# Graph network on one core: mixing and attention products by single graphs on parts of the TensorE array, compact probabilities, x halves moved by DMA, and an order for each kind of slot

## The chip, the core and the metric

The kernel runs on one core of a Trainium2 chip. Its time is device microseconds for one launch; lower is better. Three runs gave a median of 1462.35 us (1462.16 to 1462.95). One further execution was profiled; it took 1463.45 us.

## What is computed

The input x is 128 graphs of 64 nodes with 256 features, adj their 0/1 adjacency. Three layers of this come first (l = 0, 1, 2), then one graph attention layer, each part with residuals and layer norms:

```python
si = x @ attn_w[l, :d]; sj = x @ attn_w[l, d:]
scores = leaky(si[:, :, None] + sj[:, None, :] + attn_b[l])
attn = softmax(where(adj + eye > 0, scores, -inf), axis=-1)
h = layernorm(x + einsum('bij,bjd->bid', attn, x), g1[l], beta1[l])      # mixing
x = layernorm(h + gelu(h @ W1[l] + b1[l]) @ W2[l] + b2[l], g2[l], beta2[l])
...
u = _layernorm(x_in + x)
Wh = u @ W; e = where(adj > 0, leaky(s_i + s_j), -9e15)
attention = softmax(e, axis=1)
out = _layernorm(u + leaky(einsum('bij,bjf->bif', attention, Wh)))
```

W1 is 256 x 1024 and W2 1024 x 256. All of it is fp32; the large products are split into high and low halves.

## The kernel before, in words

**Tiles.** A tile is 128 partitions holding two graphs of 64 nodes; four tiles (T = 4), that is 8 graphs, make a group. There are 16 groups, each passes three layers, so there are 48 jobs; `layer_of` and `buf_of` say which layer and which of four x buffers a job has. A round is 12 jobs: four groups, layer by layer.

**Slots.** The program is one list per engine, written slot by slot (`Slot`, line 51). In slot q the hidden and output products of job q run (`mlp`), beside the norm after job q - 1 (`norm`), the mixing of job q + 1 (`mix`), the softmax of job q + 2 (`score`) and the score products of job q + 3 (`pair`). A group that has finished its third layer passes the attention layer in the following slots: sum with the input (`gat_sum`), norm of u (`gat_stats`), softmax (`gat_soft`), the two products (`gat_wh`), final sum, norm and store (`gat_out`). After the last job five tail slots finish the last four groups. Each engine goes through its steps strictly in the order in which they stand; semaphores order the engines among each other.

**TensorE** (from line 696; the order of a slot is at 906 to 928). `first_half(m)` (`mlp1`, lines 703 to 715) makes block m of 128 hidden features, six products of 512 columns (L712, L713, L714), into one of two PSUM banks; it needs `gl_ready` of block m - 2, the low half that VectorE subtracts (L988; L996 for the next job's first block), and block 0 needs `htl_ready`, the low half of the turned rows (L1211). `second_half(m)` (L722, L724, L726) adds block m to the output, twelve products of 256 columns. `probs_turn` (L848) turns four 128 x 128 blocks of probabilities, in which each pair of graphs stands block by block on a diagonal with zeros beside; `mixing` (L863) multiplies each with the tile of x, four fp32 products over the full array, into `big`. `z_turn` (L875) turns the normalised rows. `pair_spread` (L887, L891) and `gat_pairs` (L796, L797) make the score sums. `au` (L779) multiplies u by the attention block, eight fp32 products with 128 moving columns; `wu` (L818) multiplies the result by W.

**VectorE** (from 931): sums after the output products (`mlp_sum`, L1037), statistics of norms (L958), `gl_part` (L988), the identity added to the turned probabilities (`probs_out`, L1197, 512 columns), softmax steps, scores (L974), and the maximum of the leaky step of the attention layer (`gat_leaky`, L1079). **ScalarE**: gelus (L539, L540), norms (L547), the turned rows (L636, L638), exponentials, and the scaled copy for the leaky step (L587). **POOL**: deviations of norms (L373), the row gains of h (L482, L484), sums of u (L471) and of the output (`out_sum`, L463), and the probabilities: `rsel` (L421), an 8-column helper with a zero for the other graph, then `pw` (L427), 512 columns; `grsel` and `gpw` (L390, L396) are the same for the attention layer. **SP** issues all DMAs (L329 adj, L338 u, L344 adj turned, L348 store), in one queue, with waits between them.

Of the kernel before, what the change touches and what calls it, by code (L numbers as in the profile page):

```python
# [47 lines left out]
class Slot:  # L48
# [6 lines left out]
    def __init__(self, q, jobs):  # L55
# [15 lines left out]
        def gat(step):  # L71
# [12 lines left out]
        self.gat_out = gat(5)  # L84
        self.fresh = self.pair if self.pair is not None and layer_of(self.pair) == 0 else None


def graph_net_kernel(nc, x, adj, attn_w, attn_b, W1, b1, W2, b2, g1, beta1, g2, beta2, gat_W, gat_a, out):
# [15 lines left out]
    with ExitStack() as ctx:  # L104
# [6 lines left out]
        def sem(name):  # L111
# [39 lines left out]
        pw = sb("pw", [P, T, P])  # L151
        pt = sb("pt", [P, T, P])
# [4 lines left out]
        rsel = sb("rsel", [P, T, per_tile])  # L157
# [21 lines left out]
        gpw = sb("gpw", [P, T, P])  # L179
# [4 lines left out]
        grsel = sb("grsel", [P, T, per_tile])  # L184
# [14 lines left out]
        big_t = big[:, :].rearrange("p (t d) -> p t d", t=T)  # L199
# [8 lines left out]
            half_inverse probs_done probs_turned  # L208
# [3 lines left out]
            gmax_done gshifted gexp_done gsums_done gsum_inverse ghalf_inverse gprobs  # L212
            au_done ut_ready gmix_done gmix_scaled gmix_leaky out_added""".split()
        S = {n: sem(n) for n in names}
        x_in = [sem(f"x_in{i}") for i in range(BUFS)]
        x0_in = sem("x0_in")
        w_in = [sem(f"w_in{i}") for i in range(2)]
# [45 lines left out]
        def _(sp_eng):  # L263
# [4 lines left out]
            def load_x(g):  # L268
                sp_eng.dma_start(xb[:, g % BUFS], x_g[g]).then_inc(x_in[g % BUFS], 16)

# [50 lines left out]
            for j in slots:  # L321
# [4 lines left out]
                if j.fresh:  # L326

                    sp_eng.wait_ge(S["mask_edges"], upto_gat(j.fresh - 1 if j.fresh % ROUND else j.fresh - ROUND + 3))
                    sp_eng.dma_start(adj_a[:], adj_g[group_of(j.fresh)]).then_inc(S["adj_a_in"], 16)  # L329
                if q in (-2, -1):  # L330
# [3 lines left out]
                if j.gat_in is not None:  # L334
                    b = buf_of(j.gat_in)

                    sp_eng.wait_ge(out_in[b], 16 * (q // ROUND + 1))
                    sp_eng.dma_start(u[:, b], x_g[group_of(j.gat_in)]).then_inc(u_in[b], 16)  # L338
# [6 lines left out]
                if j.gat_out is not None:  # L345
                    b = buf_of(j.gat_out)
                    sp_eng.wait_ge(normed["out"], upto_gat(j.gat_out))
                    sp_eng.dma_start(out_g[group_of(j.gat_out)], u[:, b]).then_inc(out_in[b], 16)  # L348

            for o_sem in out_in:  # L350

                sp_eng.wait_ge(o_sem, 16 * (groups // BUFS + 1))
# [3 lines left out]
        def _(pool):  # L356
# [24 lines left out]
            for j in slots:  # L381
                def gat_probabilities(n):
# [4 lines left out]
                    if group_of(n) >= 1:  # L387
                        pool.wait_ge(S["gprobs"], upto_gat(n) - 1)
                    own_half = same_graph[:].rearrange("p (o a j) -> p o a j", o=1, a=per_tile)[:, :, :, 0]
                    pool.tensor_tensor(grsel[:, :, :], own_half.broadcast_to([P, T, per_tile]),  # L390
                                       gri[:].rearrange("p (t o) -> p t o", o=1).broadcast_to([P, T, per_tile]),
                                       ALU.mult).then_inc(S["ghalf_inverse"], 1)
                    pool.wait_ge(S["ghalf_inverse"], upto_gat(n))
                    if group_of(n) >= 1:
                        pool.wait_ge(S["au_done"], upto_gat(n, KD) - KD)
                    pool.tensor_tensor(  # L396
                        gpw[:, :, :].rearrange("p t (a j) -> p t a j", a=per_tile),
                        gex[:, :, :].rearrange("p t (o j) -> p t o j", o=1).broadcast_to([P, T, per_tile, nodes]),
                        grsel[:, :, :].rearrange("p t (a o) -> p t a o", o=1).broadcast_to([P, T, per_tile, nodes]),
                        ALU.mult).then_inc(S["gprobs"], 1)  # L400
# [12 lines left out]
                def probabilities():  # L413
# [4 lines left out]
                    if j.score >= 1:  # L418
                        pool.wait_ge(S["probs_done"], upto(j.score - 1))
                    own_half = same_graph[:].rearrange("p (o a j) -> p o a j", o=1, a=per_tile)[:, :, :, 0]  # L420
                    pool.tensor_tensor(rsel[:, :, :], own_half.broadcast_to([P, T, per_tile]),  # L421
                                       ri[:].rearrange("p (t o) -> p t o", o=1).broadcast_to([P, T, per_tile]),
                                       ALU.mult).then_inc(S["half_inverse"], 1)
                    pool.wait_ge(S["half_inverse"], upto(j.score))
                    if j.score >= 1:
                        pool.wait_ge(S["probs_turned"], upto(j.score - 1))
                    pool.tensor_tensor(  # L427
                        pw[:, :, :].rearrange("p t (a j) -> p t a j", a=per_tile),
                        ex[:, :, :].rearrange("p t (o j) -> p t o j", o=1).broadcast_to([P, T, per_tile, nodes]),
                        rsel[:, :, :].rearrange("p t (a o) -> p t a o", o=1).broadcast_to([P, T, per_tile, nodes]),  # L430
                        ALU.mult).then_inc(S["probs_done"], 1)
# [26 lines left out]
                def out_sum():  # L458
# [4 lines left out]
                    pool.tensor_tensor(u[:, b], u[:, b], gat_room(j.gat_out), ALU.add).then_inc(S["out_added"], 1)  # L463
# [38 lines left out]
                if j.tail:  # L502
                    gat_columns(j.gat_soft)
                    mlp_deviation()
# [797 lines left out]
```

## Time and profile before

| | us |
|---|---|
| median of three runs | 1462.35 |
| the profiled execution | 1463.45 |
| its span, first to last instruction | 1461.7 |
| TensorE busy | 1379.6 |
| VectorE busy | 1175.4 |
| ScalarE busy | 1046.1 |
| POOL busy | 718.4 |
| mean granted TensorE clock, share of full | 0.989 |

The profile is one execution. TensorE (PE in the rows) has two streams, products and weight loads (PEld). Products are pipelined: the duration of one is longer than the step to the next one's start, so time is counted from start to start. A group of instructions is given as line, engine, operation, output<-inputs and count, then busy us, mean ns of one, and the engine's idle time just before them with what ended it. DVE is VectorE, ACT ScalarE, SPq the queue of SP. `128*128` ahead of a product is the part of the array that it uses.

### The profile page before, as it was taken

The numbers are of one execution on the slowest core, as the hardware profiler recorded it, in microseconds if no ns is written. First come the engines' busy times: TensorE is split into PE (matmuls) and PEld (weight loads), VectorE is DVE, ScalarE is ACT, GpSimd is POOL, SyncE is SP. The second block draws the span as 40 slices with busy tenths as digits, with TensorE's granted clock in tenths as the row PEclk, the third lists the DMA queues.
The fourth block names the chain that finished last, engine by engine and source line by source line (L and its number), as shares of the span: only waits on it lengthen the run. The fifth ranks groups of instructions, "written<-read, shape, count | busy, mean of one in ns | idle before, by whom it ended". The sixth has DMA issues, their size and how long they took to land. (4 is left out here: it accounts for less than half of the span.)

```text
span 1461.7 us, 25231 instructions
## 1 busy us (share of the span) xinstructions
PE 1379.6 (94%) x8629; PEld 1227.8 (84%) x8629; DVE 1175.4 (80%) x3477; ACT 1046.1 (72%) x1703; POOL 718.4 (49%) x634
## 2 busy tenths in 40 slices
PE   3999999999999999999999999999999999999964
PEld 2788899888989898887888989898898988889853
DVE  5888777788797887879888797888979788796785
ACT  3688677786687777767777687776767777786644
POOL 1443544546543554455545443655455445445544
PEclk9999999999999999999999999999999999999998
DMA  7201000011000000111100000001100000020001
GB/s 248 62 30 33 1 1 1 1 48 40 15 19 1 16 4 1 52 33 47 37 1 19 1 19 2 30 23 47 52 19 19 1 1 19 1 62 1 29 10 60
DMA packets 47981, 40.57 MB, mean 28 GB/s; under 512 B 18120, under 2 KB 46060, under 8 KB 47852
## 3 DMA queue, kind: packets, MB, share of 16 engines
q1 hardware_dynamic: 47852, 38.95, 8.7%
q8 instruction: 68, 1.11, 0.3%
q14 instruction: 61, 0.50, 0.1%
HBM read 30.56 MB, written 8.39 MB: 27 GB/s over the span
## 5 line engine op out<-in xcount | busy, mean ns | idle before, releaser
L539 ACT ACTIVATE gh<-hid,cols 128x512 fp32r<-128x512 f32 x384 | 265.3, 691 | 312.8 <-PE hid L714 309.7
L722 PE MATMUL ff<-w2h,gh 128*128 128x256 f32 x1536 | 453.4, 295 | 0.0
L726 PE MATMUL ff<-w2h,gl 128*128 128x256 f32 x1536 | 434.9, 283 | 0.0
L724 PE MATMUL ff<-w2l,gh 128*128 128x256 f32 x1536 | 433.1, 282 | 0.0
L712 PE MATMUL hid<-hth,w1h 128*128 128x512 f32 x768 | 314.1, 409 | 29.6 <-DVE htl L1211 11.8
L988 DVE TENSOR_TENSOR gl<-hid,gh 128x512 fp32r<-128x512 f32 x336 | 229.4, 685 | 118.1 <-ACT hid L540 113.2
L714 PE MATMUL hid<-hth,w1l 128*128 128x512 f32 x768 | 304.2, 396 | 0.0
L713 PE MATMUL hid<-htl,w1h 128*128 128x512 f32 x768 | 303.7, 395 | 0.0
L722 PEld LDWEIGHTS ff<-w2h,gh 128*128 128x128 f32 x1536 | 290.1, 189 | 7.8
L724 PEld LDWEIGHTS ff<-w2l,gh 128*128 128x128 f32 x1536 | 289.9, 189 | 7.2
L726 PEld LDWEIGHTS ff<-w2h,gl 128*128 128x128 f32 x1536 | 289.3, 188 | 0.0
L540 ACT ACTIVATE hid<-hid,cols 128x512 f32<-128x512 f32 x384 | 251.9, 656 | 0.0
L712 PEld LDWEIGHTS hid<-hth,w1h 128*128 128x128 f32 x768 | 145.3, 189 | 72.5 <-DVE gl L988 16.9
L421 POOL TENSOR_TENSOR rsel<-same_graph,ri 128x8 f32<-128x8 f32 x48 | 9.7, 203 | 377.2 <-DVE ri L1191 377.2
L714 PEld LDWEIGHTS hid<-hth,w1l 128*128 128x128 f32 x768 | 145.2, 189 | 33.5
L713 PEld LDWEIGHTS hid<-htl,w1h 128*128 128x128 f32 x768 | 145.7, 190 | 20.5
L547 ACT ACTIVATE xb<-xb,nb_mlp,rd_mlp 128x256 f32<-128x256 f32 x192 | 99.9, 591 | 32.0 <-POOL nb_mlp L375 29.7
L484 POOL TENSOR_TENSOR xb<-xb,hb_row 128x1024 f32<-128x1024 f32 x48 | 115.4, 2404 | 3.8
L482 POOL TENSOR_TENSOR xb<-xb,g_row 128x1024 f32<-128x1024 f32 x48 | 115.7, 2410 | 0.1
L547 ACT ACTIVATE xb<-big,nb_mix,rd_mix 128x256 f32<-128x256 f32 x192 | 92.7, 571 | 7.5 <-POOL nb_mix L375 6.5
L863 PE MATMUL big<-xb,pt 128*128 128x256 f32 x384 | 92.5, 384 | 0.8 <-DVE pt L1197 0.8
L456 POOL TENSOR_TENSOR xb<-xb,be_row 128x1024 f32<-128x1024 f32 x32 | 77.1, 2409 | 25.1 <-DVE xb L1052 24.6
(118 smaller groups left out, 2360.9 us busy)
## 6 DMA issues: line engine op xcount, KB each, us to landing
u<-in_x_dram SPq DMA_DIRECT2D x16, 512.0 KB, 4.4
out_dram<-u SPq DMA_DIRECT2D x16, 512.0 KB, 2.9
xb<-in_x_dram SPq DMA_DIRECT2D x15, 512.0 KB, 3.8
u<-in_L_gnn_W_dram SPq DMA_DIRECT2D x3, 1024.0 KB, 5.9
wh<-in_L_gnn_W_dram SPq DMA_DIRECT2D x3, 1024.0 KB, 6.0
adj_a<-in_adj_dram SPq DMA_DIRECT2D x16, 128.0 KB, 2.6
adj_t<-in_adj_dram SPq DMA_DIRECT2D x16, 128.0 KB, 2.3
g_row<-in_L_gnn_g_dram SPq DMA_DIRECT2D x2, 384.0 KB, 9.2
```

The lines of the kernel that those rows point to most:

```text
L482: pool.tensor_tensor(xb[:, b], xb[:, b], row_of(g1_row, j.mix), ALU.mult).then_inc(S["h_scaled"], 1)
L484: pool.tensor_tensor(xb[:, b], xb[:, b], row_of(hb_row, j.mix), ALU.add).then_inc(S["h_ready"], 1)
L539: act.activation(gh[:, m % 4], hid[:, m % 2], ACT.Gelu, bias=cols[:, c:c + 1])
L540: act.activation(hid[:, m % 2], hid[:, m % 2], ACT.Gelu, bias=cols[:, c:c + 1]).then_inc(S["gelu_done"], 1)
L547: a = act.activation(y[:, t], (y if src is None else src)[:, t], ACT.Identity, bias=nb[name][:, t:t + 1], scale=rd[name][:, t:t + 1])
L712: pe.matmul(hid[:, m % 2], w1h[:, l, k, f], hth[:, b, k], start=(k == 0), stop=False)
L713: pe.matmul(hid[:, m % 2], w1h[:, l, k, f], htl[:, b, k], start=False, stop=False)
L714: a = pe.matmul(hid[:, m % 2], w1l[:, l, k, f], hth[:, b, k], start=False, stop=(k == KD - 1))
L722: pe.matmul(ff[:, t], gh[:, m % 4, n], w2h[:, l, m], start=(m == 0 and t % 2 == 0), stop=False, skip_group_check=True)
L724: pe.matmul(ff[:, t], gh[:, m % 4, n], w2l[:, l, m], start=False, stop=False, skip_group_check=True)
L726: a = pe.matmul(ff[:, t], gl[:, m % 4, n], w2h[:, l, m], start=False, stop=(m == M - 1), skip_group_check=True)
L988: dve.tensor_tensor(gl[:, m % 4], hid[:, m % 2], gh[:, m % 4].bitcast(F32), ALU.subtract).then_inc(S["gl_ready"], 1)
```

## The change

- **Compact probabilities.** `pw` and `gpw` hold 64 columns a tile, not 128; `rsel` and `grsel` are gone. Two tiles' probabilities are turned together: two turns for each job, not four. `probs_out` adds the identity on 256 columns.
- **Mixing by single graphs.** Eight products of 64 rows by 64 columns of the array, 256 moving columns each, not four over the full array. After the turn the probabilities of tile t lie on the partitions `rows_of(t)`, and a product needs x on the same partitions; for half of the graphs it isn't there, so a DMA writes those halves of x to `xs` (two transfers of 128 KB for each job). The products of odd and even tiles write different PSUM banks.
- **Attention product by single graphs.** Sixteen products of 64 rows by 128 columns of the array with 64 moving columns, not eight with 128; ScalarE copies the result once all are done.
- **Leaky step** of the attention layer: one ScalarE activation (Prelu) for each half, in place of a scaled copy and a maximum by VectorE. In the tail the final sum is made by VectorE in halves, and the last four stores go in halves.
- **Orders.** The final sum, norm and store of a group come one slot later (except for the last round), so that steps `stats`, `soft` + out and `project` fall into three successive slots. Each slot has a kind (`kind_of`), and each engine has its own order for each kind and for each tail slot.

```diff
-            for n in range(q - step - 2 * BUFS, q - step + 1):
+            for n in range(q - step - more - 2 * BUFS, q - step + 1):
-                    held = 2 * buf_of(n) if n + ROUND < jobs else 0
+                    held = 2 * buf_of(n) + more if n + ROUND < jobs else 0
-        self.gat_out = gat(5)
+        self.gat_out = gat(5, 1)
+        self.kind = self.kind_of(jobs)
...
+            def load_swapped(n):
+                b = buf_of(n)
+                if n == 0:
+                    sp_eng.wait_ge(x0_in, 16 * T)
+                elif layer_of(n) == 0:
+                    sp_eng.wait_ge(x_in[b], 16 * (n // ROUND + (1 if b else 0)))
+                else:
+                    sp_eng.wait_ge(S["x_ready"], upto(n - BUFS))
+                if n >= 2:
+                    sp_eng.wait_ge(S["mix_done"], upto(n - 2, T * per_tile))
+                for s in range(2):
+                    sp_eng.dma_start(xs[rows_of(s), n % 2], xb[rows_of(1 - s), b, s::2]).then_inc(xs_in[n % 2], 16)
...
+                if q >= -1:
+                    load_swapped(j.score)
...
-                    pool.tensor_tensor(rsel[:, :, :], own_half.broadcast_to([P, T, per_tile]), ...
-                    pool.tensor_tensor(
-                        pw[:, :, :].rearrange("p t (a j) -> p t a j", a=per_tile),
-                        ex[:, :, :].rearrange("p t (o j) -> p t o j", o=1).broadcast_to([P, T, per_tile, nodes]), ...
+                    pool.tensor_tensor(pw[:, :, :], ex[:, :, :], ri[:].rearrange("p (t o) -> p t o", o=1).broadcast_to(
+                        [P, T, nodes]), ALU.mult).then_inc(S["probs_done"], 1)
...
-                        act.activation(w[:, 2 * h:2 * h + 2], wh_banks(j)[:, 2 * h:2 * h + 2], ACT.Copy,
-                                       scale=SLOPE).then_inc(S["gmix_scaled"], 1)
+                        act.activation(w[:, 2 * h:2 * h + 2], wh_banks(j)[:, 2 * h:2 * h + 2], ACT.Prelu,
+                                       alpha=SLOPE).then_inc(S["gmix_leaky"], 1)
...
-                            a = pe.matmul(big_k[:, k, t * P:(t + 1) * P], u[:, b, t, k * P:(k + 1) * P], gpw[:, t],
-                                          start=True, stop=True)
-                        a.then_inc(S["au_done"], 1)
+                            for a in range(per_tile):
+                                i = rows_of(a)
+                                o = pe.matmul(big_u[:, a, k, t], u[i, b, t, k * P:(k + 1) * P], gpw[i, t], start=True,
+                                              stop=True)
+                                if k == KD - 1 and t == T - 1:
+                                    o.then_inc(S["au_done"], 1)
...
-                    for t in range(T):
-                        a = pe.transpose(turn[:, t], pw[:, t], ident[:])
+                    for c in range(T // 2):
+                        a = pe.transpose(turn[:, c], pw[:, 2 * c:2 * c + 2].rearrange("p t n -> p (t n)"), ident[:])
...
+                    pe.wait_ge(xs_in[j.mix % 2], 16 * 2 * (j.mix // 2 + 1))
                     for t in range(T):
-                        a = pe.matmul(big_t[:, t], pt[:, t], xb[:, b, t], start=True, stop=True)
+                        i = rows_of(t)
+                        for a in range(per_tile):
+                            y = xb[i, b, t] if a == t % 2 else xs[i, j.mix % 2, t // 2]
+                            pe.matmul(big_s[rows_of(a), t % 2, t // 2], pt[i, t // 2, a * nodes:(a + 1) * nodes], y,
+                                      start=True, stop=True).then_inc(S["mix_done"], 1)
```

TensorE's order in a slot before, and in the new kind "plain":

```
before: first 1, au, first 2, probs_turn, second 0, first 3, mixing, second 1, first 4, second 2,
        pair_spread, first 5, first 6, z_turn, gat_pairs, second 3, first 7, wu, second 4,
        next_half, second 5, last_half
plain:  first 1, probs_turn, first 2, mixing, first 3, second 0, second 1, first 4, second 2,
        first 5, first 6, z_turn, pair_spread, second 3, first 7, second 4, second 5,
        next_half, last_half
```

VectorE's in "plain": probs_out, gl 1, mlp_statistics, gl 2, gl 3, mix_statistics, new_mask, gl 4, x_gain, gl 5, low_rows 0, softmax_shift, gl 6, low_rows 1, gl 7, scores, softmax_sums, next_first. In the slot ahead of job 0, `pair_spread` stands before `z_turn`, and in the very first one the scores before the mask. In the first tail slots the statistics of the last u stand first, and in the third the final sum and statistics of an earlier group stand before the last group's softmax shift.

## Rows read from the trace of the kernel before

**Rows 1.** The page: busy us, share of the span, instructions of TensorE.
```profile
PE 1379.6 (94%) x8629; PEld 1227.8 (84%) x8629; DVE 1175.4 (80%) x3477; ACT 1046.1 (72%) x1703; POOL 718.4 (49%) x634
```
**Rows 2.** Busy time by stretch: stretch, its us, busy of each engine, granted clock, DMA.
```profile
34.80:66.50 31.70, 28.41 (x168) 24.32 (x167) 26.73 (x69) 23.07 (x33) 10.09 (x10) 0.95 0.24 74
66.50:1351.40 1284.90, 1262.64 (x7978) 1128.58 (x7977) 1051.01 (x3083) 953.68 (x1551) 647.47 (x559) 1.00 0.07 20
1351.40:1380.60 29.20, 27.46 (x167) 24.41 (x166) 21.01 (x67) 20.27 (x36) 18.02 (x14) 0.94 0.00 1
1380.60:1405.20 24.60, 23.72 (x160) 21.29 (x160) 18.48 (x52) 14.83 (x25) 9.12 (x9) 1.00 0.15 49
1405.20:1461.70 56.50, 26.23 (x133) 21.64 (x132) 39.56 (x143) 23.80 (x47) 28.54 (x29) 0.82 0.13 42
```
**Rows 3.** Groups by line, TensorE's products, 66.5 to 1351.4 us.
```profile
L712 PE MATMUL hid<-hth,w1h 128*128 128x512 f32 x721 | 293.8, 408 | 22.3 <-DVE htl L1211 9.6 <-DVE gl L996 7.7 <-DVE gl L988 4.7
```
**Rows 4.** Groups by line, TensorE's weight loads, 66.5 to 1351.4 us.
```profile
L712 PEld LDWEIGHTS hid<-hth,w1h 128*128 128x128 f32 x721 | 136.0, 189 | 61.1 <-DVE gl L996 12.9 <-DVE htl L1211 12.8 <-DVE gl L988 12.0
...
L779 PEld LDWEIGHTS big<-gpw,u 128*128 128x128 f32 x192 | 23.3, 192 | 1.0
...
L796 PEld LDWEIGHTS side<-eye_b,m 128*128 128x128 bf16 x48 | 3.0, 98 | 0.1
```
**Rows 5.** Busy time by stretch: three successive slots in the middle.
```profile
504.80:591.20 86.40, 85.17 (x541) 76.14 (x540) 70.84 (x215) 64.70 (x108) 42.39 (x38) 1.00 0.03 9
```
**Rows 6.** Timeline of TensorE (start us, us, operation, xcount): turns and mixing.
```profile
743.59 0.60 PE L848 MATMUL side<-ident,pw 128*128 128x128 f32 x4
743.95 0.37 PE L722 MATMUL ff<-w2h,gh 128*128 128x256 f32 x1
744.15 0.28 PE L724 MATMUL ff<-w2l,gh 128*128 128x256 f32 x1
744.27 0.28 PE L726 MATMUL ff<-w2h,gl 128*128 128x256 f32 x1
...
746.85 1.89 PE L863 MATMUL big<-xb,pt 128*128 128x256 f32 x8
748.39 0.47 PE L722 MATMUL ff<-w2h,gh 128*128 128x256 f32 x1
748.70 0.28 PE L724 MATMUL ff<-w2l,gh 128*128 128x256 f32 x1
```
**Rows 7.** Timeline of TensorE: the attention product.
```profile
710.82 1.95 PE L779 MATMUL big<-gpw,u 128*128 128x128 f32 x16
712.52 0.47 PE L712 MATMUL hid<-hth,w1h 128*128 128x512 f32 x1
712.84 0.39 PE L713 MATMUL hid<-htl,w1h 128*128 128x512 f32 x1
```
**Rows 8.** Timeline of TensorE: four bf16 products of 64 moving columns.
```profile
521.72 0.28 PE L796 MATMUL side<-eye_b,m 128*128 128x64 bf16 x4
521.84 0.68 PE L797 MATMUL side<-gsj,same_graph 128*128 128x256 f32 x2
```
**Rows 9.** Timeline of TensorE: a typical wait between two slots.
```profile
585.44 0.50 PE L712 MATMUL hid<-hth,w1h 128*128 128x512 f32 x1 [0.77 <-DVE htl L1211]
```
**Rows 10.** Groups by line of the whole span: VectorE, then POOL.
```profile
L1197 DVE TENSOR_TENSOR pt<-side,ident 128x512 f32<-128x512 f32 x48 | 32.9, 686 | 27.1 <-PE side L848 27.1
...
L427 POOL TENSOR_TENSOR pw<-ex,rsel 128x512 f32<-128x512 f32 x48 | 50.1, 1044 | 3.8
```
**Rows 11.** The page's DMA issues: xcount, KB each, us to landing.
```profile
adj_a<-in_adj_dram SPq DMA_DIRECT2D x16, 128.0 KB, 2.6
```
**Rows 12.** Timeline of TensorE: the first hidden product of job 0.
```profile
33.31 0.51 PE L712 MATMUL hid<-hth,w1h 128*128 128x512 f32 x1 [1.75 <-DVE htl L1211]
```
**Rows 13.** Timeline of VectorE and of POOL in the tail.
```profile
1423.81 1.40 DVE L958 BATCH_NORM_STATS2 st_u<-u 128x6 f32<-128x256 f32 x4
...
1450.19 2.35 POOL L463 TENSOR_TENSOR u<-u,wh 128x1024 f32<-128x1024 f32 x1
```

More of the change, by code:

```diff
@@ L83, in __init__, with kind_of @@
         self.gat_wh = gat(4)
-        self.gat_out = gat(5)
+        self.gat_out = gat(5, 1)
+        self.kind = self.kind_of(jobs)
         self.fresh = self.pair if self.pair is not None and layer_of(self.pair) == 0 else None
+    def kind_of(self, jobs):
+        if self.q < BUFS:
+            return "first"
+        if self.q >= jobs - 2:
+            return "last" if self.q == jobs - 1 else "last but one"
+        if self.gat_wh is not None:
+            return "project"
+        if self.gat_soft is not None:
+            return "soft"
+        return "stats" if self.gat_stats is not None else "plain"
 def graph_net_kernel(nc, x, adj, attn_w, attn_b, W1, b1, W2, b2, g1, beta1, g2, beta2, gat_W, gat_a, out):
@@ L216, in graph_net_kernel @@
         x0_in = sem("x0_in")
+        xs_in = [sem(f"xs_in{i}") for i in range(2)]
         w_in = [sem(f"w_in{i}") for i in range(2)]
@@ L575, in out_norm, with gat_leaky @@
                         return
-                    normalise("out", u[:, buf_of(n)], upto_gat(n))
-                def gat_scaled():
+                    normalise("out", u[:, buf_of(n)], upto_gat(n), half=S["out_half"] if n + ROUND >= jobs else None)
+                def gat_leaky():
                     if j.gat_wh is None:
@@ L666, in _ @@
                 if j.q == -1:
+                    mix_norm()
                     split_high()
+                    turned_rows(0)
+                    exps()
+                    turned_rows(1)
+                    next_gelu()
+                    continue
+                if j.kind == "first":
+                    gelus(1)
+                    gelus(2)
+                    split_high()
+                    gelus(3)
+                    mlp_norm()
+                    gelus(4)
                     mix_norm()
+                    gelus(5)
+                    gelus(6)
@@ L901, in _ @@
                     mixing()
+                    pair_spread()
+                    z_turn()
+                    next_half()
+                    continue
+                if j.kind == "first":
+                    first_half(1)
+                    probs_turn()
+                    first_half(2)
+                    mixing()
+                    second_half(0)
+                    first_half(3)
+                    second_half(1)
+                    first_half(4)
+                    pair_spread()
+                    second_half(2)
+                    first_half(5)
+                    first_half(6)
+                    z_turn()
+                    second_half(3)
+                    wa_turn()
+                    first_half(7)
+                    second_half(4)
+                    second_half(5)
+                    next_half()
+                    last_half(6)
+                elif j.kind == "plain":
+                    first_half(1)
+                    probs_turn()
+                    first_half(2)
+                    mixing()
+                    first_half(3)
+                    second_half(0)
+                    second_half(1)
+                    first_half(4)
+                    second_half(2)
+                    first_half(5)
+                    first_half(6)
@@ L963, in statistics @@
                 a.then_inc(mean_done[name], 1)
+                if name in ("u", "out") and count > 1:
+                    dve.wait_ge(nb_ready[name], count - 1)
                 dve.wait_ge(mean_done[name], count)
```

703 lines of the change are left out of this document (527 added, 176 removed).

## Prediction, made before the changed kernel ran

> **What bounds the kernel.** I read the shares of the engines first, then busy time by stretch, then TensorE's groups, then single stretches of its timeline. TensorE is busy 94% of the span [rows 1]. The span falls in four parts [rows 2]. Ahead of 34.8 us there is the start. From 66.5 to 1351.4 us, 1284.9 us for 45 steady slots, TensorE idles 22.3 us only, at full clock (1.00, the 2.4 GHz level). The two last slots and the tail follow; in the tail, 56.5 us, TensorE works 26.2 us at a granted clock of 0.82 and no engine is full. So the middle is a sum of TensorE pitches and the tail a chain of dependences. In the middle all of TensorE's idle time stands before the first product of a hidden block (L712), ended by VectorE in 32 waits [rows 3]; the weight loads of the same line, which begin earlier and so are not hidden by the pipeline's end, waited 37.7 us for it [rows 4]. Real waits are thus between 22 and 38 us. VectorE is the next engine: 70.8 of 86.4 us in three typical slots [rows 5]; ScalarE has 64.7. A change pays here if it takes pitches from TensorE or removes these waits.
>
> How one operation is priced: from its start to the next one's start, and the following pair of starts is compared with the usual pitch. Mixing (L863) starts at 746.85, the next product at 748.39, and that one's own successor comes 0.31 us later (748.70 by the pitch of 0.12, drawn out by 0.19): 1.73 us in all, or 8 records of 0.215 us for 4 products, two records each [rows 6]. The probability turns (L848), 743.59 to 743.95, with a successor 0.20 instead of 0.12 us later (744.15, 744.27), are 4 records of 0.108 [rows 6]. The attention product (L779) is 710.82 to 712.52 plus 0.1: 16 records of 0.112 [rows 7]. There is no discount at the switch between the number types, and no charge.
>
> **Turns.** Two instead of four per job: 2 x 0.108 x 48 = **-10.4 us**, straight from TensorE's line.
>
> **Mixing on quarters of the array.** 4 products become 8, each 64 rows by 64 columns of the array, with the same 256 moving columns: 16 records instead of 8. If nothing overlaps, a record keeps 0.215 and the block is 3.44 us; if four quarters always work together it is 16 x 0.054 = 0.86 us. I take 0.108. The two records of one product use the same quarter, so the second has to follow the first at 0.215; records start in the order written, so the next product can only start beside that second record. Two quarters work at a time, 16 x 0.108 = 1.73 us, what it costs now. Around the block the array must change its division; the nearest row is the end of a record that the pipeline hides: L724 lasts 0.28 us and its successor starts 0.12 later, so 0.16 to 0.17 per emptying [rows 6]. Bounds 0 and 2 x 0.17; I take one: +0.17 x 48 = **+8 us**. The Trainium skill, "TensorEngine Tiling (Array Packing)", Key Properties, says that a change of tiling mode drains the engine; that speaks against the change, and at two drains for each block my sum would be 8 us higher.
>
> **Attention product by graphs.** 8 products with 128 columns become 16 with 64, on two row halves, weights still 128 columns wide: 32 records. Bounds: 0.03 us a record, the pitch at which L796 streams 64 columns (four records from 521.72 to 521.84) [rows 8], gives 0.9 us; 0.112, if the weight load sets L779's pitch today, gives 3.6. The load of L779 lasts 192 ns against 98 for L796, so at least 0.09 us of it is loading [rows 4]. Two halves that load beside each other give 0.056 a record, 1.8 us, as now. I take that, plus 0.17 for the switch: 16 x 0.17 = **+3 us**.
>
> **Orders for each kind of slot.** The other engines' lists change with TensorE's. A typical wait is the 0.77 us before L712 at 585.44 for the low half of the hidden block [rows 9]; their sum is in [rows 3, 4]. The new orders put two output blocks (1.43 us each) between a hidden block and the one that needs its buffer, place mixing early and space the attention work over three slot kinds, by moving the final sum and store one slot later. Of 22 to 38 us, I take **-18 us** in the middle; bounds -30 and +5, since a list that is wrong by one VectorE block (0.7 us, as L1197) costs that in each slot of its kind. What comes late next is the low half of the hidden block, VectorE's. Relief there: the probability sum (L1197, 686 ns) halves, -0.34 x 48, and the leaky maximum leaves VectorE; POOL's product (L427, 1044 ns) halves too and its 8-column helper goes [rows 10]. Their worth is zero while TensorE bounds; without that cover a VectorE at 82% (70.8 of 86.4) would be nearer to the bound. ScalarE's leaky step is one instruction for one.
>
> **Moved halves of x.** Two DMAs of 128 KB for each job, 12 MB more. A transfer of 128 KB lands in about 2.6 us [rows 11]. They are issued a slot, some 26 us, before mixing reads them. On SP's queue they stand behind the store and the load of u, which wait for the final norm and for the store's landing; behind them wait load_x and adj_t. That a wait of SP, at most the rest of one slot, uses up a whole slot is not seen: 0 us, and what it costs when it fails is a stall of a few us in 16 slots.
>
> **Start, last slots, tail.** At the start the chain to the first hidden product at 33.31 [rows 12] loses the scores' wait behind the mask, the POOL helper, half a turn and half a sum, some 2.5 us, but the pairs of job 1 now stand before the turn of z on TensorE and cost 2 of it back; slot 0 idles 3.3 us of its 31.7 [rows 2], part of which goes, since job 1's softmax is earlier: **-3 us**, bounds 0 and -6. Slots 46 and 47 idle 2.6 us [rows 2]: **-2**. In the tail the statistics of the last u started at 1423.81 with no idle time before them, so VectorE itself was late: it ran another job's scores and edges first, some 4 us, which now come later. The final sum was one POOL operation of 2.35 us at 1450.19 [rows 13]; it becomes two of VectorE (0.69 each, the shape of L1197 [rows 10]), the first of them hidden; the store goes in halves. Against that, VectorE does the final statistics of job 45 ahead of job 47's shift, which gives back some 3 of these 4. Sum 1.1 + 0.6 (POOL product) + 1.7 (final sum) + 1 (first half of the statistics) + 0.5 (store) = **-5**, bounds -9 and +2.
>
> **Sum.** -10.4 + 8 + 3 - 18 - 3 - 2 - 5 = -27. Span 1461.7 becomes 1434.7; the profiled execution took 1463.45, 1.75 more than its span, so 1436.4, and it was 1.1 above the median of the runs, 1462.35. Forecast **1436 us**.
>
> **Rivals.**
> 1. *Four quarters at once.* The second record of a product doesn't hold the next one back. Mixing 0.86 + 0.17 instead of 1.73, -0.70 x 48 = -34; the attention product 0.9 + 0.17, -12. In place of the +11 above, -46: 1436 - 57 = 1379. VectorE and ScalarE then have less cover and I give half of the 18 us back: **1389 us**. For it: only the quarter's own load and stream are tied. Against: records start in order in every row. The Trainium skill, "TensorE: Matmul & The Clock Gate", Part 3, reports 16 small tiles at 10.6 times the speed of one after another, which is this rival, and in the same place that products keep strict order, which is my forecast's step; no row here has a divided array.
> 2. *No overlap.* A quarter's record takes 0.215 after the other, since each stream has its own way from memory that may be shared. Mixing is 3.44 + 0.17, +1.88 x 48 = +90, the attention product 3.6 + 0.17, +31: 1436 - 11 + 121 = **1546 us**. If only the two row halves overlap, three of eight second records are hidden, 2.8 us, +1.24 x 48 = +60, near 1490. This decides for slower as soon as the two blocks cost over 38 us more than now, which is a mean mixing record above 0.155 us. For it: nothing in the trace shows two records at once.
> 3. *Weights bound the attention product.* Mixing as forecast, but L779's 0.112 is its weight load and stays: +1.8 x 16 = +29, **1465 us**, slower by a little. For it: the load's 192 ns [rows 4].
> 4. *The orders don't do it.* A list stalls as often as before: 1436 + 18 = 1454, inside the forecast's own range.
>
> **Chances.** Forecast 0.50, own range 1418 to 1460 (stall bounds -30 to +5 us and the switches' bounds). Rival 1: 0.22. Rival 2, with its half form: 0.17. Rival 3: 0.11. Range: down to rival 1's 1385 and up to the half form of rival 2, 1492, which leaves out about 0.17. A measurement here can tell about 0.2%, 3 us, from no change. Faster: 0.48 + 0.22 = 0.70 less some of 4, **0.68**; same **0.05**; slower **0.27**.
>
> **What would show it.** Steps right: mixing's block of 16 records, start to next start, near 1.7 to 2.1 us; the attention block near 1.8 to 2.1; turns 0.22; plain slots near 26.1 us; TensorE's idle time before L712 in the middle under 10 us; last output product to end shorter by 5. Wrong: starts within a mixing block four at a time at 0.86 in all (rival 1), or 0.215 apart (rival 2); the attention block at 3.6 (rival 3); TensorE idle before mixing, ended by a DMA of xs. Most of the risk is one quantity, the pitch on a divided array, which nothing before shows.

## The result and the profile after

| | before | after |
|---|---|---|
| median of the runs, us | 1462.26 (1462.01 to 1462.95, 4 runs) | 1400.93 (1400.07 to 1407.15, 4 runs) |
| profiled execution; its span, us | 1463.45; 1461.7 | 1401.27; 1399.5 |

The ratio is 0.9589, 95% interval 0.9561 to 0.9617: 61 us less, where 26 were forecast. The time lies inside the range of 1385 to 1492, but outside the forecast's own, 1418 to 1460.

TensorE's share has risen to 96% and it issues 544 instructions more, in 38 us less busy time (the page of after; its rows answer to [rows 1], [rows 10] and [rows 11], in this order):

```profile
PE 1341.9 (96%) x9173; PEld 1163.4 (83%) x9173; DVE 1102.3 (79%) x3453; ACT 1042.6 (75%) x1703; POOL 667.1 (48%) x566
...
L456 POOL TENSOR_TENSOR pw<-ex,ri 128x256 f32<-128x256 f32 x48 | 29.6, 618 | 280.3 <-DVE ri L1507 280.3
...
xs<-xb SPq DMA_DIRECT2D x96, 128.0 KB, 2.4
```

Busy time by stretch of after, as in [rows 2] (stretch, its us, busy of TensorE, weight loads, VectorE, ScalarE and POOL, granted clock, DMA share, GB/s): slot 0, the 45 steady slots, slots 46 and 47, the tail.

```profile
34.90:61.80 26.90, 26.52 (x175) 22.86 (x174) 23.02 (x67) 20.32 (x30) 7.69 (x6) 0.98 0.36 104
61.80:1295.60 1233.80, 1227.82 (x8439) 1068.45 (x8438) 982.00 (x3059) 952.21 (x1551) 609.64 (x503) 1.00 0.11 30
1295.60:1320.50 24.90, 24.90 (x172) 21.92 (x171) 17.17 (x60) 18.02 (x32) 11.03 (x11) 1.00 0.01 2
1320.50:1344.90 24.40, 22.43 (x146) 19.88 (x145) 19.46 (x60) 16.22 (x28) 12.87 (x11) 1.00 0.16 49
1344.90:1399.50 54.60, 30.23 (x213) 24.10 (x211) 38.27 (x143) 24.07 (x47) 17.30 (x22) 0.80 0.14 44
```

The edges of these stretches don't stand at the same places as in [rows 2], so the comparison goes from product to product: a slot runs from the first product of its second hidden block to that of the next slot, and the tail begins at the last output product.

| part, us | before | after | measured | forecast |
|---|---|---|---|---|
| start, to slot 0 | 34.82 | 34.94 | +0.1 | -3 with slot 0 |
| slot 0 | 31.72 | 26.84 | -4.9 | |
| slots 1 to 45 | 1284.83 | 1233.83 | **-51.0** | -17 |
| slots 46 and 47 | 52.08 | 49.27 | -2.8 | -2 |
| tail | 58.22 | 54.61 | -3.6 | -5 |

(The -17 are the sum's -10.4 + 8 + 3 - 18, counted there over all 48 jobs and 16 groups; the steady slots hold 45 and 12 of them.) The parts at both ends are less sure than the steady slots. Three runs below leave the tail as in after (`same_quarter_next`, `two_quarters`, `no_xs`) and each took 52.9 us in it, 1.7 less than the profiled execution of after, while the start took 34.4, 37.4 and 34.5 us. The steady slots of `no_xs` are within 0.2 us of after's. The surprise lies in the steady slots alone, where TensorE idles 6.0 us (1233.80 - 1227.82) against 22.3 [rows 2, 3]. TensorE's groups there, in after (line, names, shapes, count, busy us, mean ns, idle ahead and what ended it):

```profile
L904 PE MATMUL ff<-w2h,gh 128*128 128x256 f32 x1440 | 415.4, 288 | 4.8 <-DVE gl L1302 4.8
...
L894 PE MATMUL hid<-hth,w1h 128*128 128x512 f32 x720 | 296.6, 412 | 1.0 <-DVE htl L1529 1.0
...
L1052 PE MATMUL big<-xb,pt 64*64 64x256 f32 x360 | 49.2, 389 | 0.0
L1052 PE MATMUL big<-xs,pt 64*64 64x256 f32 x360 | 48.6, 389 | 0.0
...
L963 PE MATMUL big<-gpw,u 64*128 64x64 f32 x384 | 24.0, 275 | 0.0
L1033 PE MATMUL side<-ident,pw 128*128 128x128 f32 x90 | 17.8, 278 | 0.0
```

The wait ahead of the first hidden product, 22.3 us before, is 1.0; what idle time is left stands ahead of output products (L904). Busy times are no price where records overlap: 97.8 us are written down for the mixing's 720 records, but the timeline shows what they cost. One mixing block of after, between two hidden blocks (start us, us, operation, xcount):

```profile
656.27 0.39 PE L896 MATMUL hid<-hth,w1l 128*128 128x512 f32 x1
656.59 0.43 PE L1052 MATMUL big<-xb,pt 64*64 64x256 f32 x1
656.60 0.43 PE L1052 MATMUL big<-xs,pt 64*64 64x256 f32 x2
656.61 0.62 PE L1052 MATMUL big<-xb,pt 64*64 64x256 f32 x2
656.86 0.38 PE L1052 MATMUL big<-xs,pt 64*64 64x256 f32 x2
656.88 0.57 PE L1052 MATMUL big<-xb,pt 64*64 64x256 f32 x2
657.08 0.38 PE L1052 MATMUL big<-xs,pt 64*64 64x256 f32 x2
657.09 0.57 PE L1052 MATMUL big<-xb,pt 64*64 64x256 f32 x2
657.30 0.38 PE L1052 MATMUL big<-xs,pt 64*64 64x256 f32 x2
657.31 0.38 PE L1052 MATMUL big<-xb,pt 64*64 64x256 f32 x1
657.62 0.50 PE L894 MATMUL hid<-hth,w1h 128*128 128x512 f32 x1
657.95 0.39 PE L895 MATMUL hid<-htl,w1h 128*128 128x512 f32 x1
```

Sixteen records start in four steps, at 656.59, 656.86, 657.07 and 657.29, four within 0.02 us. (The timeline joins neighbours of one name into a row, so the first record of a step can stand at the end of an x2 row that began in the step before.) All four quarters work at once. The second and third steps take 0.2155 us each, what one record cost on the full array (0.215), so the eight products are priced at 4 x 0.2155 = 0.86 us. The rest is the switch: the product ahead (656.27) keeps 0.32 us to its successor and the one behind (657.62) 0.335, where the usual pitch of a hidden product is 0.23; the first step takes 0.27 and the last 0.32. With start to start from 656.27 to 657.95 less two usual pitches, the block is 1.22 us, 0.36 of it for going to quarters and back. Before it was 1.73 [rows 6].

The attention block and the two turns behind it, in after's timeline:

```profile
1018.22 0.40 PE L896 MATMUL hid<-hth,w1l 128*128 128x512 f32 x1
1018.55 2.00 PE L963 MATMUL big<-gpw,u 64*128 64x64 f32 x32
1020.48 0.44 PE L1033 MATMUL side<-ident,pw 128*128 128x128 f32 x2
1020.68 0.36 PE L904 MATMUL ff<-w2h,gh 128*128 128x256 f32 x1
```

32 records start in 16 pairs, 0.112 us from pair to pair; together with the switch the block takes about 2.1 us against 1.79 [rows 7]. The turns take 0.22 against 0.44. So of the -51.0 in the steady slots, mixing is -0.50 x 45 = -22.6, the turns -9.9, the attention blocks +0.3 x 12 = +4, and -22 remain for the waits: 16 of them are visible as idle time (22.3 against 6.0), the other 6 were not traced further. A plain slot shows it without waits: 26.17 before, 25.45 after, and -0.72 is -0.50 - 0.22.

TensorE waits four times for over 0.5 us in the steady slots of after, 5.8 us in all; three of them, from its timeline:

```profile
649.03 0.39 PE L904 MATMUL ff<-w2h,gh 128*128 128x256 f32 x1 [1.94 <-DVE gl L1302]
675.06 0.50 PE L894 MATMUL hid<-hth,w1h 128*128 128x512 f32 x1 [0.96 <-DVE htl L1529]
985.77 0.39 PE L904 MATMUL ff<-w2h,gh 128*128 128x256 f32 x1 [1.93 <-DVE gl L1302]
```

In the tail VectorE's last statistics of u and the last final sum answer to [rows 13]:

```profile
1360.66 1.37 DVE L1270 BATCH_NORM_STATS2 st_u<-u 128x6 f32<-128x256 f32 x4
...
1390.51 0.69 DVE L1394 TENSOR_TENSOR u<-u,wh 128x512 f32<-128x512 f32 x1 [0.97 <-ACT wh L673]
```

Counted from the last output product (1344.89; 1403.48 before), the statistics start at 15.8 instead of 20.3 us, and the sum ends at 46.3 instead of 49.1. VectorE's detour is gone, and 4.5 us of it arrive at the statistics. That only 2.8 are left at the sum belongs to this one execution: in `same_quarter_next`, `two_quarters` and `no_xs`, with the same tail, the statistics start at 15.8 too, but the sum ends at 44.6, 4.5 before the 49.1. In the stretch between, 20 to 40 us behind the last output product, the granted clock was 0.83 in after and 1.00 in these three; before had 0.90.

### The profile page after: what moved, and what is told of

It reads as the page before. It is cut to its first block and busy times, and to the rows that moved or that the text cites. A ratio compares the mean times of both kernels' runs of the same rounds, so it can differ in the third digit from the quotient of the medians.

```text
span 1399.5 us, 26354 instructions
## 1 busy us (share of the span) xinstructions
PE 1341.9 (96%) x9173; PEld 1163.4 (83%) x9173; DVE 1102.3 (79%) x3453; ACT 1042.6 (75%) x1703; POOL 667.1 (48%) x566
## 5 line engine op out<-in xcount | busy, mean ns | idle before, releaser
L904 PE MATMUL ff<-w2h,gh 128*128 128x256 f32 x1536 | 443.3, 289 | 6.4 <-DVE gl L1302 6.3
L904 PEld LDWEIGHTS ff<-w2h,gh 128*128 128x128 f32 x1536 | 290.2, 189 | 26.4 <-DVE gl L1302 16.5
L1302 DVE TENSOR_TENSOR gl<-hid,gh 128x512 fp32r<-128x512 f32 x336 | 228.1, 685 | 73.0 <-ACT hid L624 71.6
L456 POOL TENSOR_TENSOR pw<-ex,ri 128x256 f32<-128x256 f32 x48 | 29.6, 618 | 280.3 <-DVE ri L1507 280.3
L1529 DVE TENSOR_TENSOR htl<-big,hth 128x512 fp32r<-128x512 f32 x96 | 64.8, 685 | 68.5 <-ACT big L724 68.4
```

The source lines that it names most:

```text
L904: pe.matmul(ff[:, t], gh[:, m % 4, n], w2h[:, l, m], start=(m == 0 and t % 2 == 0), stop=False, skip_group_check=True)
L1302: dve.tensor_tensor(gl[:, m % 4], hid[:, m % 2], gh[:, m % 4].bitcast(F32), ALU.subtract).then_inc(S["gl_ready"], 1)
```

## Experiments

Two questions. First, what does a product on a quarter cost, and does its place in the written order matter? My step (the second record of a product holds the next product back) stands against rival 1 (a quarter waits for itself only). Second, how did the waits go? One view is that products and orders are separate gains that add up (A in the expectations); its rival is that they don't add, since one changes the other's waits (B). For the pitch, C is that a quarter waits for itself only, and D that the written order binds. Runs of before beside them had medians of 1463.73, 1463.48 and 1462.72 us. Where a run has a ratio, it is to these. A run with one time has no interval, and its plain slots are compared, which repeat within 0.01 us.

### The pitch on quarters

**Same quarter next.** All products are kept, but the two of a quarter are written one behind the other.

```diff
-for t in range(T):
-    i = rows_of(t)
-    for a in range(per_tile):
+for s in range(2):
+    i = rows_of(s)
+    for a in range(per_tile):
+        for c in range(T // 2):
```

> The eight products of mixing in another order: the two that use the same quarter of the array stand next to each other. Theory C (each quarter works off its own products, and the engine looks past one that has to wait): starts stay four at a time, block 1.23 us, time 1401 us. Theory D (records start in one fixed sequence that only happened to alternate between quarters): a product waits for its neighbour on the same quarter, 13 of 16 records 0.215 us apart, block near 2.8 + 0.36 us, time 1401 + 48 x 1.9 = 1492 us; if only the second product waits and quarters overlap by halves, 1.7 + 0.36 us, 1441 us.

Measured: 1401.21 us, plain slots 25.48, a block of 1.248 us. The first two steps of a block in its timeline:

```profile
657.48 0.43 PE L1053 MATMUL big<-xb,pt 64*64 64x256 f32 x1
657.50 0.44 PE L1053 MATMUL big<-xs,pt 64*64 64x256 f32 x2
657.52 0.60 PE L1053 MATMUL big<-xb,pt 64*64 64x256 f32 x2
657.76 0.39 PE L1053 MATMUL big<-xs,pt 64*64 64x256 f32 x2
```

In written order the products read xb, xb, xs, xs, xs, xs, xb, xb; the starts go xb, xs, xs, xb. The first product of each quarter starts ahead of the second product of the first quarter, although that was written before them. The written order between quarters doesn't bind; it costs 0.02 us a block. The Trainium skill, "TensorE: Matmul & The Clock Gate", Part 3, says that products start and end in program order without reordering; these rows don't agree with it for starts on different quarters, and here the measurement decides.

**Two quarters.** All sixteen records use rows 0 to 63 of the array, so only the two column halves are left. (Odd tiles are computed from the wrong rows: the output isn't the reference's.)

```diff
-i = rows_of(t)
+i = rows_of(0)
```

> All eight products of mixing use rows 0 to 63 of the array, alternating between the two column halves; what is multiplied is x and the probabilities of the lower partitions only, so the mixing of the output differs. Theory C: two quarters work at a time, 8 starts of 0.215 us, block 1.72 + 0.36 us, time 1401 + 48 x 0.86 = 1442 us. If column halves of one row half can't work together: 3.44 + 0.36 us, 1525 us. Two quarters at a time was the form in which I had forecast the changed mixing.

Measured: 1438.31 us, a block of 2.078 us, plain slots 26.33, idle 6.1 us in the steady slots.

```profile
675.48 0.40 PE L896 MATMUL hid<-hth,w1l 128*128 128x512 f32 x1
675.81 1.95 PE L1051 MATMUL big<-xb,pt 64*64 64x256 f32 x16
677.68 0.50 PE L894 MATMUL hid<-hth,w1h 128*128 128x512 f32 x1
678.02 0.39 PE L895 MATMUL hid<-htl,w1h 128*128 128x512 f32 x1
```

Eight steps of 0.2155 and again 0.354 for the switch. This is the form that the forecast had given to the whole mixing, and it costs 1438 us. That this lies 2 us from the forecast is in part luck: its switch is 9 us dearer than forecast in 48 jobs, and its waits shrank by some 26 us in the steady slots (1268.7 against 1284.8, with +16 for mixing, -10 for the turns and +4 for attention) instead of 18. With two and with four quarters the pitch is 0.2155 divided by the quarters at work, and that one quantity carries 37 us.

**Split mixing.** The block is cut in two, with one hidden or output block between the halves.

```diff
-mixing()
+mixing(0)
 first_half(3)
+mixing(1)
```

> Mixing in two halves of four products with the next hidden or output block between them, in every slot but the first ones: one more change of the array's division and back per job. If a change there and back costs the 0.36 us that the trace of the changed kernel shows as the block's time beyond 4 x 0.217: +17 us, 1418 us. If it costs the 0.17 us of my forecast: +8, 1409 us. If the 0.36 is a cost of the first loads only and hidden in shorter blocks: 1401 us. Later mixing may add some waits in single kinds of slot.

Measured: 1445.35 us. A half block is 0.795 us, 2 x 0.795 - 1.225 = **0.365 us for the second switch**, and a plain slot is 25.79, 0.34 more than after. So the switch is paid each time, 16 us here. The other 28 us were in none of the expected times. They are waits (waits view, steady slots: us in total, times, longest):

```profile
PE ff L904 <- DVE gl L1308: 12.4, 12, 2.1
PE hid L894 <- DVE gl L1308: 12.0, 15, 1.2
```

Mixing ends later, VectorE waits for it (57.0 us ahead of its statistics in the steady slots, 14.2 in after), and the low halves behind them in its list come later too. The slots of kind `stats` went from 25.7 to 27.3 us, those of `project` from 30.9 to 32.4. An order written for each kind has no slack there.

**Attention product on the full array; on quarters.** Twice the same product in another form, all else as after.

```diff
 full_au:
-o = pe.matmul(big_u[:, a, k, t], u[i, b, t, k * P:(k + 1) * P], gpw[i, t], ...)
+a = pe.matmul(big_k[:, k, t * P:(t + 1) * P], u[:, b, t, k * P:(k + 1) * P], gpw[:, t], ...)
 (with the block-diagonal gpw and its two POOL steps)
 quarter_au:
+for c in range(2):
+    f = k * P + c * nodes
+    o = pe.matmul(big_u[rows_of(c), a, k, t], u[i, b, t, f:f + nodes], gpw[i, t], ...)
```

> The changed kernel with the attention product alone back on the full array (8 products of 128 moving columns, block-diagonal gpw made by POOL in two steps). By the blocks of the two traces, 1.79 against 2.09 us, 16 times: 4.7 us faster than the changed kernel, 1396 us. If POOL's longer product (1.24 against 0.6 us) then ends a wait of TensorE, nothing is gained: 1401 us or more.

> The attention product on quarters of the array: 32 products of 64 x 64 with 64 moving columns in place of 16 of 64 x 128. The trace of the changed kernel shows a pair of records each 0.112 us for weights of 128 columns and 64 moving columns. If half as wide a weight halves what is loaded and four quarters work together, 16 steps of 0.056 + 0.36 us = 1.3 instead of 2.09 us: -13 us, 1388 us. If the step stays at 0.112 for four records, it is 1.8 + 0.36, no gain: 1401 us. If the engine can't start 64 records in such a time, slower.

Measured: on the full array 1400.43 us (0.9574, 0.956 to 0.9589), no different from after. Its `project` slots are 31.07 against 30.95, though the products take 0.3 us less: POOL's product is the longer one again, and TensorE's weight loads wait for it.

```profile
PEld big L970 <- POOL gpw L439: 7.1, 12, 0.8
```

On quarters 1388.45 us (0.9486, 0.9471 to 0.9502), **12.5 us under after and the fastest version of all**. `project` slots are 30.11, 0.84 less, x 12 = 10.1, which is all that the steady slots lose (1223.7 against 1233.8). Another 2.0 lies between the tails of the two profiled executions (52.6 against 54.6), and 1.7 of it is the slow stretch of after's tail told of above; against the 52.9 of the other runs 0.3 is left. So the form itself is worth 10 to 11 us. A block in its timeline:

```profile
680.51 1.16 PE L965 MATMUL big<-gpw,u 64*64 64x64 f32 x64
681.60 0.33 PE L1035 MATMUL side<-ident,pw 128*128 128x128 f32 x1
```

64 records in 1.1 us, four each 0.058, half of the 0.112 that a pair on row halves takes. The mean weight load falls from 188 to 134 ns:

```profile
L965 PEld LDWEIGHTS big<-gpw,u 64*64 64x64 f32 x768 | 12.3, 134 | 4.4 <-issue 4.0 <-POOL gpw L433 0.4
```

With 64 moving columns either form streams for the same time; what differs is the width of the weights, and with it how many parts of the array work at once. The pitch goes with the width, 0.112 for 128 columns and 0.058 for 64, so I take the load of the weights for what sets it; no run changes the width alone.

### Products and orders

**Both products on the full array, new orders.** Block-diagonal probabilities with POOL's helper, four turns, no xs, the orders of after.

```diff
-pw = sb("pw", [P, T, nodes])
-pt = sb("pt", [P, T // 2, P])
-xs = sb("xs", [P, 2, T // 2, D])
+pw = sb("pw", [P, T, P])
+pt = sb("pt", [P, T, P])
```

> The changed kernel with both products back on the full array: block-diagonal probabilities, four turns, mixing as four products, the attention product as eight, no moved x; the new orders stay. Theory A (the two parts of the change add up): mixing costs 1.73 instead of 1.23 us in 48 jobs (+24), the turns 0.44 instead of 0.22 (+10.6), the attention product 1.79 instead of 2.09 in 16 jobs (-4.7): 1401 + 30 = 1431 us. Theory B (part of what looks like the orders' gain is the time that the shorter mixing frees): the waits before the hidden blocks come back too, 1440 us or more.

Measured: 1444.31 us (0.9871, 0.9842 to 0.9899). Steady slots 1272.3, 12.5 less than before; plain slots 26.18 as before (they never waited), `project` slots 32.0, 0.6 more than before. The waits there are POOL's:

```profile
PE side L1027 <- POOL pw L450: 4.6, 12, 0.4
PEld side L1027 <- POOL pw L450: 9.8, 12, 0.8
PEld big L958 <- POOL gpw L419: 6.2, 12, 0.6
```

The new orders count on compact probabilities (618 ns for pw in one step, against 1044 and a helper before).

**Divided products, one old order.** Each engine has its old order in the main slots; the final sum still comes a slot later.

```diff
-if j.kind == "first": ... elif j.kind == "plain": ... (each engine)
+out_sum(); mlp_deviation(); spread_columns(); gat_columns(j.gat_soft); ...
```

> The changed kernel with the one old order of each engine in all main slots; divided products, moved x, start and tail stay new. Theory A: the waits that left the middle (22 us), slot 0 (5) and slot 46 (4) come back: about 1428 to 1432 us. Theory B: the shorter products alone kept most of the waits away, so 1415 us or less.

Measured: 1444.12 us (0.9869, 0.9841 to 0.9898), steady slots 1268.9, idle 31.7 us, tail 61.6. Neither view had this: it is worse than A's 1428 to 1432 by 12 us or more, and B had expected 1415 or less, with most waits kept away by the shorter products. `stats` slots are 25.42, but `soft` slots 29.1, and slots 23 and 35, 32.5 to 32.9:

```profile
PE hid L763 <- DVE gl L1055: 12.9, 13, 2.8
PE hid L763 <- DVE gl L1063: 12.1, 12, 1.5
PE hid L763 <- DVE htl L1282: 4.6, 7, 0.9
```

**Neither.** Full array and one old order, the final sum still a slot later.

```diff
-pw = sb("pw", [P, T, nodes])
+pw = sb("pw", [P, T, P])
...
-if j.kind == "first": ...
+out_sum(); mlp_deviation(); spread_columns(); gat_columns(j.gat_soft); ...
```

> Full-array products and the one old order together; of the change only the leaky step on ScalarE, the later final step and the new start and tail are left. Theory A: both parts add up, 1401 + 30 + 28 = 1459 us, 3 less than before by the shorter tail. Theory B: 1450 us or less, or more than 1465, if the parts interact.

Measured: 1468.03 us (1.0036, 1.0023 to 1.0050), **slower than before**. What differs from before is the moved final step, the leaky step on ScalarE and the new start and tail. Most of it shows where the final step moved: `soft` slots 29.4 instead of 27.5, `stats` 26.17 instead of 27.57, and 2.3 us more in the tail. Moving the final sum without a new order puts it where the softmax already is.

**Divided products alone.** The main slots are as before in their orders and in the place of the final step; the start, the tail and the leaky step on ScalarE stay new.

```diff
-self.gat_out = gat(5, 1)
+self.gat_out = gat(5)
 (and one old order per engine in the main slots)
```

> The divided products, compact probabilities and moved x in the one old order, and the final step of the attention layer back in its old slot, so that the main slots are those of the kernel before. Blocks and turns alone take 24 + 10.6 - 5 = 30 us off 1462: 1432 us, plus whatever waits change, less 3 to 5 by the new tail: 1428 us if the waits stay. If the shorter products turn into waits before the hidden blocks: 1440 us or more. In the old order with the final step one slot later it was 1444, with waits before the hidden blocks of the slots that hold both softmax and final step; if that move was what made them, this one is near 1428.

Measured: 1436.97 us (0.9823, 0.9804 to 0.9843), steady slots 1262.3, 22.6 less than before, where the blocks themselves give 28.7. The time lies between the two that were expected, 1428 and 1440. The other 6 went into waits: idle 26.4 us, 4 more than before, ahead of hidden blocks.

```profile
PE hid L763 <- DVE htl L1282: 12.8, 16, 0.9
PE hid L763 <- DVE gl L1063: 7.4, 12, 1.1
PE hid L763 <- DVE gl L1055: 4.2, 4, 1.8
```

In the steady slots products alone give 22.6 us, orders alone 12.5, both 51.0: 16 more than their sum. Most of the 16 can be seen: 6 are the waits just named, and some 8 are the `project` slots of `full_array` (32.0 where 31.4 would do, x 12). A shorter TensorE slot reaches VectorE's late results earlier and waits for them; the new orders bring those results forward, and need POOL's short probabilities for it. The leaky step on ScalarE is in all of these runs, and none shows it by itself; the 12.5 of the orders hold it and the moved final step too.

**No moved halves of x.** (Half of the mixing's products read the wrong rows of xb: the output isn't the reference's.)

```diff
-y = xb[i, b, t] if a == t % 2 else xs[i, j.mix % 2, t // 2]
+y = xb[i, b, t]
```

> The changed kernel without the moved halves of x: mixing takes the x that lies on its partitions, so half of the graphs are mixed with another graph's x and the output differs; no transfer to xs and no wait for it. If the transfers are hidden, as forecast: 1401 us. If they hold SP's queue or the mixing: some us less.

Measured: 1399.18 us; the steady slots take 1234.0 against 1233.8 us in all, each within 0.04 us of after's but for slots 10, 22 and 23 (0.1 to 0.3, of both signs). The 96 transfers are hidden.

**Low part first.** In `quarter_au`, VectorE makes its seventh low part ahead of the scores in slots of kind `stats`, against the 1.94 us waits shown above.

```diff
 low_rows(1)
-next_pair_scores(0, 1)
 gl_part(7)
+next_pair_scores(0, 1)
```

> The attention product on quarters (1388 us), and in slots of the kind stats VectorE's low half of block 7 before the next job's scores instead of behind them. The trace shows three waits of TensorE for this low half, up to 2.0 us, in slots 10, 22 and 34, and loads that began late in 11 more: -5 us, 1384 us. If the scores, 3 us of VectorE, then reach the softmax late: no gain, 1388 us or more.

Measured: 1397.16 us (0.9548, 0.9532 to 0.9564), 9 us **slower** than without the edit. The `stats` slots fell from 25.7 to 25.47, as meant; but the `soft` slots rose from 26.35 to 27.55, and slot 23 took 31.08. In one such slot the scores start 1.6 us later and POOL's product 1.0 later, and the turns wait for it in the next slot:

```profile
PE side L1035 <- POOL pw L456: 12.3, 12, 1.9
```

An edit that takes away 0.25 us in one kind of slot costs 1.2 in the next.

## Why the prediction missed the size

**The step that failed** is in the paragraph on mixing: "records start in the order written, so the next product can only start beside that second record. Two quarters work at a time". I had read an order of starts off rows in which every record used the whole array, where nothing else is possible. All four quarters work at once (after's timeline), even when the order is written against it (`same_quarter_next`), and my own form, built as `two_quarters`, gives 2.078 us and 1438 us. Its term, +8 us, should have been 0.86 + 0.36 - 1.73 = -0.50, x 48 = -24: a mistake of 32 us, nearly all of the 35 between 1436 and 1401. It was bounded (0.86 to 3.44), and rival 1 named it; the chance of 0.22 was too low, since in it only one reason, taken from undivided rows, stood against it.

**The switch** was taken at 0.17, one emptying, with 2 x 0.17 as the bound; it is 0.36 (0.365 by `split_mixing`), a little beyond that bound, which is 9 us on 48 blocks. The Trainium skill, "TensorEngine Tiling (Array Packing)", Key Properties, says that a change of mode drains the engine; the trace's 0.36 is near two emptyings of 0.17, the case that I had put 8 us above my sum and had not taken. Inside the same term it partly hid the first mistake.

**Attention product:** 0.056 a record, right (pairs at 0.112). With the larger switch, +0.3 for each instead of +0.17, so +5 against +3 us. Rival 1 had this block at 0.9, which did not happen: a pair keeps the 0.112 that one record of 128-column weights took before, so rival 3's limit seems the right one (by `quarter_au`, above), at half its price since the two halves go side by side. Only `quarter_au` gets under it.

**Turns:** -0.22 each, as forecast. **Moved halves of x:** 0 us, as forecast and shown by `no_xs`. Prelu needs no further table load: ScalarE's four groups of them have the same counts (47, 34, 13 and 1) before and after, and one step takes 0.60 us where the scaled copy took 0.59.

**Orders:** -22 us in the waits against -18, inside the bounds; the idle time in the steady slots, 6.0 us, is under the 10 that I had named as the sign. That they keep this worth at the shorter slot was not argued in the sum (rival 1 had halved it) and is no effect of the orders alone, which give 12.5 us in these slots: the size is right in part by luck. The worth of POOL's shorter product was put at zero while TensorE bounds, and that doesn't hold with the new orders: with the long one back, TensorE's weight loads wait for it (9.8 and 6.2 us in `full_array`, 7.1 in `full_au`). What is late next is VectorE's low half of a hidden block (gl, L1302), as I had said, but ahead of output products (L904), not of hidden ones.

**Start and ends:** start and slot 0 together -4.8 against -3, and the tail -3.6 against -5 (-5.3 in the three other runs with this tail), both within their bounds; slots 46 and 47 -2.8 against -2, without bounds. One execution of each kernel can't tell the start's and the tail's from their forecasts.

**Rival 1** said 1389 us from mixing and attention at four quarters, half the orders and a switch of 0.17; it had the mechanism. It missed 1401 by the attention product and the switches, some 25 us too little, of which halving the gain of the orders, 9 instead of 22, hid 13. Rival 2 (no overlap) and its half form fell with the four starts in 0.02 us.

## What to carry to other kernels

The order of starts seen in full-array products did not hold on a divided array: here divided products cost the pitch of one record for each set of independent tiles, plus 0.30 to 0.36 us for each stay in the divided form, so keep each stay whole. When moving columns are few (64 here), try dividing the weights' columns too. After products have been shortened, read the waits anew before reordering, and judge an order by the kinds of slots behind it as well as by its own: taking 0.25 us from one kind cost 1.2 in the next.

## What the runs showed that I had not expected

- A record of 64 rows x 64 columns with 256 moving columns keeps its own quarter for 0.2155 us, as a full-array record does, and four quarters run at this rate together, with starts 7 ns apart (13 when written against the order).
- Products on different quarters start out of the written order (`same_quarter_next`, 1.248 us a block against 1.225).
- Going to quarters and back costs 0.36 us a block, in full-clock stretches, between hidden blocks: 0.354 with two quarters, 0.356 with four, 0.365 for a second stay. With four, 0.09 of it shows on the product ahead, 0.05 in the first step, 0.11 behind the last one and 0.10 on the first product behind.
- Four 64x64 weight loads with 64 moving columns take 0.058 us, a pair of 64x128 takes 0.112.
